# Dummy matmuls behind the first attention stage: 97 of 108 taken out of a two-layer perceiver kernel

## The chip, the core and the metric

The kernel runs on one core of one Trainium2 chip. Its engines have their own instruction streams and meet only at semaphores: TensorE (PE, its weight loads are shown as PEld), VectorE (DVE), ScalarE (ACT), GpSimd (POOL) and SyncE (SP, which issues all transfers here). The metric is the device time of one execution in microseconds, the median of several runs. All times in the text are microseconds from the first instruction of the profiled execution, unless they are durations. TensorE's clock has two levels, 2.4 and 1.2 GHz; the profile gives the granted share as 1.00 or 0.50, and a stretch with both lies between.

## The reference

Six blocks follow each other on x of 4 x 64 rows of 256, each with a layer norm ahead of it and a residual behind it:

```python
x = x + cross_attention_16_heads(ln(x), ctx, ctx, mask)   # stage a, 1024 keys for each batch
x = x + self_attention_16_heads(ln(x)) with ALiBi         # stage b, 64 keys
x = x + experts(ln(x))            # stage d: router, argmax, 8 experts of 704 hidden
x = x + cross_attention_8_heads(ln(x), ctx)               # stage c, 1024 keys
x = x + latent_attention_16_heads(ln(x))                  # stage e: scores * decay, softmax
x = x + routed_attention(ln(x)) + dense_attention(ln(x))  # stage f: rotary, causal, 8 + 8 heads
```

All of it is float32; the kernel splits most large products into a high and a low part.

## The kernel before

The 256 rows of x are two tiles (t = 0, 1) of 128. The order of each engine's work is written out by hand, and nothing is reordered by a scheduler: an instruction waits at its semaphore, and all that stands behind it on that engine waits with it. The stages run in the order a, b, d, c, e, f; in c the stage e of tile 0 is woven in, and e of tile 1 follows it alone.

Within a stage the path goes back and forth between engines. A layer norm is DVE (statistics, L1608 to L1619) with POOL (the power -0.5, L422), then PE transposes (`norm_transposes`, L524), then an ACT copy to `xnT`. In stage b the scores go to DVE and ACT for a softmax (`normalise`, L1773), PE transposes the probabilities (L721), ACT and DVE copy them out of PSUM (L1747), PE multiplies them with the values (64x32 pieces), DVE merges the heads (L1691, L1692), and `out_proj` on PE ends the stage. Stage d picks an expert for each row on DVE (L1789 to L1814), and PE then gathers the rows with a product of `choose` and `xn_parts`, behind which it reads a register and branches (L880, L881). In stage e of tile 1 DVE multiplies the scores by a decay (L1959) while POOL splits the weights of stage f (L485, L488). Stage f has the projections for queries and keys (`wqk`, 48 matmuls), a top-8 selection and a rotation on DVE (L2040 to L2066), transposes (L1163), scores of 64x64 pieces, a softmax of four blocks (n = 0 to 3), transposes of these (L1215), values of 64x64 pieces, and a last `out_proj` of 32 recorded matmuls.

Where PE would wait for another engine, the program puts dummy matmuls ahead of the wait. They read constants, write a PSUM bank that is free then, and nobody reads what they write:

```python
def keep_clock(n, free_bank):
    for _ in range(n):
        mm(bank(free_bank), warm_w, warm_x, True, True)   # 128 columns of weights, 512 moving, bf16
```

The calls are: L664, L670 and L678 at the end of stage a (11 matmuls in all); L692, L714, L737 in b (2, then 8 and 6, then 2); L520 (6), L749 (4) and L758 (7) in d; L1055 (6) ahead of c; L1122 (6), L1124 (2), L1129 (20) and L1135 (2) in e of tile 1; L1139 (6) ahead of f's layer norm; L1211 (6 each ahead of three of the four groups of transposes) and L1223 (1 in each of the two tiles' values) in f.

Of the kernel before, what the change touches and what calls it, by code (L numbers as in the profile page):

```python
# [87 lines left out]
def build(nc, d):  # L88

    with ExitStack() as ctx:  # L90
# [172 lines left out]
        def bank(n):  # L263
            return ps[:, n, :]
# [64 lines left out]
        def keys_before(i):  # L329

            return sum(n < 4 for _, n in PIECES[:i])
# [163 lines left out]
        def _(pe):  # L495
            def mm(out, lhsT, rhs, start, stop, **kw):
                return nc.tensor.matmul(out, lhsT, rhs, start=start, stop=stop, **kw)  # L497
# [13 lines left out]
            def keep_clock(n, free_bank):  # L511


                for _ in range(n):
                    mm(bank(free_bank), warm_w, warm_x, True, True)

            def norm_transposes(layer, tiles=range(TT)):

                if layer == 2:
                    keep_clock(6, 5)  # L520
                for t in tiles:
                    pe.wait_ge(xn_ready, LN_AT[layer, t])
                    for c in range(KC):
                        last = nc.tensor.transpose(bank(LN_BANK[layer, t])[:, c * P:(c + 1) * P], xn[:, t, c * P:(c + 1) * P], ident)  # L524
                    last.then_inc(xnT_psum, 1)
# [157 lines left out]
            def self_attention():  # L683

                def penalties(b):

                    mm(bank(4 + b), ident, alibi, True, False)

                penalties(0)
                penalties(1)  # L690
                norm_transposes(1)
                keep_clock(2, 3)  # L692
                pe.wait_ge(wb_in, 16)
                pe.wait_ge(cst_in, 16)
                pe.wait_ge(small_in, 48)
                pe.wait_ge(xnT_ready, TT * 2)
                projT(1, wk_b).then_inc(sm_k, 1)
                for m in range(2):
                    for c in range(KC):
                        last = mm(bank(2 - 2 * m)[:, 0:T], wq_b[:, c, m * P:(m + 1) * P], xnT[:, c, :], c == 0, c == KC - 1)  # L700
                    last.then_inc(sm_q, 1)
                penalties(2)
                penalties(3)
                pe.wait_ge(sm_qr, 2)
                pe.wait_ge(sm_kr, 2)

                for b in range(B):
                    for m in range(2):
                        last = mm(bank(4 + b)[:, m * T:(m + 1) * T], qblk[:, m, b, :, :], kblk[:, m, b, :, :], False, m == 1)
                    last.then_inc(sm_sc, 1)  # L710
                projN(3, wv_b).then_inc(sm_v, 1)
                for t in range(TT):

                    keep_clock(8 if t == 0 else 6, 1 + t)  # L714
                    pe.wait_ge(sm_prob, 2 * (t + 1))
                    if t:
                        pe.wait_ge(sm_vr, 1)
                    for m in range(2):
                        for j in range(4):
                            at = ((t * 2 + m) * 4 + j) * P  # L720
                            last = nc.tensor.transpose(bank(2 * t + m)[:, j * P:(j + 1) * P], flatw[:, at:at + P], ident)  # L721
                        last.then_inc(sm_pT, 1)
                for t in range(TT):

                    pe.wait_ge(sm_pTr, t + 1)
                    pe.wait_ge(sm_pTr2, t + 1)
                    for m in range(2):
                        for u in range(2):
                            for j in range(4):
                                g = (t * 2 + m) * 4 + j  # L730
                                p = 4 * m + j
                                last = mm(bank(4 + 2 * t + u)[32 * j:32 * j + 32, m * P:(m + 1) * P],
                                          sval[u * S:(u + 1) * S, t, p * 32:(p + 1) * 32],
                                          flatT[u * S:(u + 1) * S, g * P:(g + 1) * P], True, True,
                                          tile_position=(u * S, 32 * j))
                    last.then_inc(sm_o, 1)
                keep_clock(2, 3)  # L737
                out_proj(1, wo_b, 2, oT, 0, ready=lambda t: pe.wait_ge(sm_oT, 2 * (t + 1)))

            self_attention()  # L740
# [5 lines left out]
                for c in range(KC):  # L746
                    last = mm(bank(0)[:, t * E:(t + 1) * E], xnT[:, c, t * P:(t + 1) * P], route_d[:, c, :], c == 0, c == KC - 1)
            last.then_inc(lg_ready, 1)
            keep_clock(4, 5)  # L749
            pe.wait_ge(rank_const, 1)  # L750
            pe.wait_ge(oh_ready, 1)

# [2 lines left out]
            mm(tally, before16[:], onehot16[:, 1:4, :].rearrange("p t e -> p (t e)"), True, False)  # L755
            mm(tally, ones16[:], onehot16[:, 0:3, :].rearrange("p t e -> p (t e)"), False, False)
            mm(tally[:, 2 * E:3 * E], ones16[:], onehot16[:, 1, :], False, True).then_inc(rank_psum, 1)
            keep_clock(7, 5)  # L758

            def experts_compact():  # L760

# [290 lines left out]
            def e_out(t):  # L1052
                out_proj(4, wo_e, 2, oT, ready=lambda t: pe.wait_ge(sm_oT, 4 + 2 * (t + 1)), tiles=[t])

            keep_clock(6, 5)  # L1055
            norm_transposes(3, [0])
            pe.wait_ge(wq_c_in, 32)
            c_project(0)
# [60 lines left out]
                pe.wait_ge(c_oT, PAIRS_C - 1 + r // 2)  # L1119
                last = mm(dst, oT[:, r, P:2 * P], wo_c[:, r, :], False, r == PAIR8 - 1)  # L1120
            last.then_inc(y_ready, 1)
            keep_clock(6, 4)  # L1122
            norm_transposes(4, [1])
            keep_clock(2, 4)  # L1124
            e_queries_keys(1)
            e_scores(1, 0)
            e_scores(1, 1)
            e_values_in(1)
            keep_clock(20, 6)  # L1129
            e_transposes(1, 0)  # L1130
            e_transposes(1, 1)
            pe.wait_ge(xnT_ready, LN_AT[5, 0])
            e_values(1, 0)
            e_values(1, 1)
            keep_clock(2, 3)  # L1135
            e_out(1)


            keep_clock(6, 5)  # L1139
            norm_transposes(5, [1])  # L1140
            pe.wait_ge(xnT_ready, TT * 6)
            for c in range(KC):
# [64 lines left out]
            f_values(1)  # L1207
            pe.wait_ge(f_vr, 4)
            for n in range(4):
                if n:  # L1210
                    keep_clock(6, 0)  # L1211
                pe.wait_ge(sm_prob, 8 + n + 1)
                for r in range(PAIR8):
                    g = n * PAIR8 + r
                    last = nc.tensor.transpose(bank(4 + n)[:, r * P:(r + 1) * P], flatw[:, g * P:(g + 1) * P], ident)  # L1215
                last.then_inc(f_pT, 1)
            for t in range(TT):

                pe.wait_ge(sm_pTr, 4 + t + 1)
                pe.wait_ge(sm_pTr2, 4 + t + 1)  # L1220
                for kind in range(2):
                    if kind:
                        keep_clock(1, 4 + 2 * t)  # L1223
                    for r in range(PAIR8):
                        for u in range(2):
                            for e in range(2):
                                g = (t * 2 + kind) * PAIR8 + r
                                h = 2 * r + e
                                at = (kind * PAIR8 + r) * S
                                last = mm(bank(2 * t + u)[e * D64:(e + 1) * D64, at:at + S],  # L1230
                                          val_f[u * S:(u + 1) * S, t, kind * INNER + h * D64:kind * INNER + (h + 1) * D64],
                                          flatT[u * S:(u + 1) * S, g * P + e * S:g * P + (e + 1) * S], True, True,
                                          tile_position=(u * S, e * D64))
                last.then_inc(f_o, 1)
# [950 lines left out]
```

## Time and profile before

| what | value |
|---|---|
| runs of the kernel | 469.49, 471.37, 474.92 us; median 471.37 |
| profiled execution | 476.1 us, of which 474.3 are the span from the first to the last instruction |
| mean granted clock of the span | 0.96 |
| PE / DVE / ACT / POOL busy | 89% / 53% / 44% / 20% of the span |
| recorded dummy matmuls | 97 of 108 (128x512, bf16; some records are missing) |

A row of the timeline reads: start, length, engine, line, operation, output from inputs, sizes, type, count, and in brackets the idle time ahead of it and whom it waited for. A float32 matmul stands as two records, a transpose and an fp32r matmul as one. A row of windows gives the length of a stretch, each engine's busy time in it, the granted clock, and the share and rate of the DMA.

### The profile page before, as it was taken

The numbers are of one execution on the slowest core, as the hardware profiler recorded it, in microseconds if no ns is written. First come the engines' busy times: TensorE is split into PE (matmuls) and PEld (weight loads), VectorE is DVE, ScalarE is ACT, GpSimd is POOL, SyncE is SP. The second block draws the span as 40 slices with busy tenths as digits, with TensorE's granted clock in tenths as the row PEclk, the third lists the DMA queues.
The fourth block names the chain that finished last, engine by engine and source line by source line (L and its number), as shares of the span: only waits on it lengthen the run. The fifth ranks groups of instructions, "written<-read, shape, count | busy, mean of one in ns | idle before, by whom it ended". The sixth has DMA issues, their size and how long they took to land.

```text
span 474.3 us, 8293 instructions
## 1 busy us (share of the span) xinstructions
PE 420.5 (89%) x3384; PEld 319.8 (67%) x3395; DVE 252.1 (53%) x482; ACT 208.7 (44%) x477; POOL 94.3 (20%) x72
## 2 busy tenths in 40 slices
PE   8699899999988988899798999999999973697996
PEld 4478787787876654555586888789887751364865
DVE  4656665666545485232647434444555349586471
ACT  2356565475543452211247346545475212143551
POOL 2140120400002002000217640081012069040000
PEclk9889999999999998999999999999999998598799
DMA  7502009100001996050872002002000170000000
GB/s 226 199 1 90 2 3 407 59 1 0 2 13 80 389 418 223 3 176 15 301 325 89 2 1 88 1 1 88 2 1 1 43 312 0 0 2 0 2 1 23
DMA packets 6682, 42.63 MB, mean 90 GB/s; under 512 B 817, under 2 KB 1457, under 8 KB 3826
## 3 DMA queue, kind: packets, MB, share of 16 engines
q1 hardware_dynamic: 6642, 42.06, 23.3%
q8 instruction: 29, 0.48, 0.4%
q14 instruction: 11, 0.09, 0.1%
HBM read 41.80 MB, written 0.26 MB: 89 GB/s over the span
## 4 chain that ended last, share of the span: by engine, by line
PE 68%; DVE 22%; ACT 5%; issue 3%; POOL 1%; DVEq 0%; ACTq 0%
PE ps L497 59%; PE ps L633 3%; DVE work L1672 3%; PE ps L939 2%; DVE wide L1959 2%; DVE nmax L1914 1%; DVE ctxN L1679 1%; PE ps L1163 1%; DVE arena L2048 1%; ACT wide L1353 1%; ACT work L1436 1%; DVE keyS L1624 1%; DVE probT L1672 1%; DVE wide L1763 1%; DVE probT_low L1624 1%
## 5 line engine op out<-in xcount | busy, mean ns | idle before, releaser
L439 POOL TENSOR_TENSOR ctxT_parts<-wide,ctxT_parts 128x512 fp32r<-128x512 f32 x24 | 32.0, 1371 | 100.6 <-DVE ctxT_parts L1629 100.6
L1672 DVE CUSTOM_DVE_ANT_0 work<-ps,fside 128x1024 f32<-128x1024 f32 x24 | 29.3, 1222 | 38.4 <-PE ps L497 38.4
L1250 ACT ACTIVATE ctxN<-ps 128x512 f32<-128x512 f32 (+1 forms) x41 | 24.4, 598 | 52.2 <-PE ps L633 42.9
L497 PE MATMUL ps<-ctxT_parts,qp_high 128*128 128x512 f32 x128 | 38.2, 401 | 0.0
L1914 DVE TENSOR_REDUCE nmax<-ps 128x1 f32<-128x1024 f32 x16 | 19.5, 1221 | 31.7 <-PE ps L497 31.7
L497 PE MATMUL ps<-probT_high,natural 128*128 128x256 f32 x256 | 33.1, 286 | 0.9 <-ACT probT_high L1250 0.9
L497 PEld LDWEIGHTS ps<-probT_high,natural 128*128 128x128 f32 x256 | 31.2, 191 | 3.8 <-issue 3.8
L497 PE MATMUL ps<-cst 128*128 128x512 bf16 (+1 forms) x105 | 31.3, 428 | 0.8 <-issue 0.4
L1250 ACT ACTIVATE arena<-ps 128x512 f32<-128x512 f32 (+2 forms) x31 | 17.9, 576 | 31.9 <-PE ps L497 31.9
L422 POOL TENSOR_TENSOR rstd<-vareps,cst 128x1 f32<-128x1 f32 x12 | 6.9, 576 | 113.5 <-DVE vareps L1610 113.4
L497 PE MATMUL ps<-ctxT_parts,wkv_high 128*128 128x512 f32 x64 | 22.8, 439 | 7.1 <-DVE keyS L1624 4.9
L1287 ACT ACTIVATE work<-work,nmax 128x1024 f32<-128x1024 f32 x24 | 27.6, 1151 | 2.6 <-DVE nmax L1672 2.4
L1624 DVE TENSOR_TENSOR probT_low<-ps,probT_high 128x512 fp32r<-128x512 f32 x32 | 20.5, 682 | 13.1 <-ACT probT_high L1250 13.1
L497 PE MATMUL ps<-keyS,qop 32*128 32x512 f32 x192 | 27.1, 413 | 0.0
L633 PE MATMUL ps<-cst,work 128*128 128x128 f32 x192 | 25.8, 277 | 1.3 <-DVE ctxN L1679 1.3
L497 PEld LDWEIGHTS ps<-ctxT_parts,qp_high 128*128 128x128 f32 x128 | 23.2, 188 | 4.8
L633 PEld LDWEIGHTS ps<-cst,work 128*128 128x128 f32 x192 | 21.0, 141 | 8.0 <-issue 7.6
L1250 ACT ACTIVATE probT_high<-ps 128x512 fp32r<-128x512 f32 x32 | 17.3, 594 | 16.3 <-PE ps L939 16.3
L497 PE MATMUL ps<-wkv_high,ctxT_parts 128*128 128x256 f32 x128 | 22.1, 296 | 2.4 <-DVE keyS L1624 2.2
L1679 DVE COPY ctxN<-ps 128x512 f32<-128x512 f32 x32 | 22.0, 686 | 3.2 <-PE ps L633 2.7
L1436 ACT ACTIVATE work<-ps,nmax 128x1024 f32<-128x1024 f32 x16 | 17.8, 1115 | 10.7 <-DVE nmax L1914 10.7
L1250 ACT ACTIVATE xnT<-ps 128x256 f32<-128x256 f32 x12 | 4.6, 384 | 39.8 <-PE ps L524 39.8
(247 smaller groups left out, 898.6 us busy)
## 6 DMA issues: line engine op xcount, KB each, us to landing
ring<-in_experts SPq DMA_DIRECT2D x3, 2176.0 KB, 11.0
wide<-in_experts SPq DMA_DIRECT2D x3, 2176.0 KB, 17.5
wide<-in_ctxT SPq DMA_DIRECT2D x6, 1024.0 KB, 5.2
arena<-in_experts SPq DMA_DIRECT2D x2, 2176.0 KB, 10.4
ring<-in_w_f SPq DMA_DIRECT2D x2, 2048.0 KB, 9.7
ring<-in_ctxN SPq DMA_DIRECT2D x3, 1024.0 KB, 9.2
wide<-in_ctxT SPq DMA_DIRECT2D x4, 512.0 KB, 6.2
wide<-in_w_e SPq DMA_DIRECT2D x1, 1088.0 KB, 14.3
```

Source lines behind the costliest of these rows:

```text
L439: ins = nc.gpsimd.tensor_tensor(ctxT_parts[:, b % 2, 0, c, at], ctxT[:, b % 2, 0, c, at], ctxT_parts[:, b % 2, 1, c, at].bitcast(F32), ALU ...
L497: return nc.tensor.matmul(out, lhsT, rhs, start=start, stop=stop, **kw)
L633: last = nc.tensor.transpose(bank(4 + n // 4)[:, n % 4 * P:(n % 4 + 1) * P], work_a[u % 4][:, n * P:(n + 1) * P], ident)
L939: last = nc.tensor.transpose(bank(4 + n // 4)[:, n % 4 * P:(n % 4 + 1) * P], work[:, u % 3, n * P:(n + 1) * P], ident)
L1250: return nc.scalar.activation(out, in_, ACT.Copy, **kw)
L1287: nc.scalar.activation(work_a[u % 4], work_a[u % 4], ACT.Exp, bias=nmax[:, u:u + 1], scale=-1.0, accum_out=rsum[:, u:u + 1]).then_inc(exp_ ...
L1436: nc.scalar.activation(work[:, u % 3, :], banks(2 * (u % 2), 2), ACT.Exp, bias=nmax[:, u:u + 1], accum_out=rsum[:, u:u + 1]).then_inc(c_p, 1)
L1624: return nc.vector.tensor_tensor(out, in_, high.bitcast(F32), ALU.subtract)
L1672: nc.vector.tensor_tensor_reduce(out=work_a[u % 4], in0=banks(2 * (u % 2), 2), in1=fside[:], scale=-1.0, scalar=BIG, op0=ALU.add, op1=ALU. ...
L1679: nc.vector.tensor_copy(probT4[:, u % 4, 4:8, :].rearrange("p n r -> p (n r)"), bank(5)).then_inc(pT_up, 1)
L1914: nc.vector.tensor_reduce(nmax[:, u:u + 1], banks(2 * (u % 2), 2), AX, ALU.max, negate=True).then_inc(c_max, 1)
L1959: link(nc.vector.tensor_tensor(dst, dst, decay.unsqueeze(1).broadcast_to([P, 8, S]), ALU.mult))
```

## The change

Fourteen calls of `keep_clock` go; the function and the calls at the end of stage a stay. No wait, no transfer, no other instruction and no order is changed, so that PE goes straight to the wait in each place. The compiled program has 97 matmuls (and their weight loads) less on PE, and the same rows on the other engines.

```diff
@@ -516,8 +516,6 @@
 
             def norm_transposes(layer, tiles=range(TT)):
 
-                if layer == 2:
-                    keep_clock(6, 5)
                 for t in tiles:
                     pe.wait_ge(xn_ready, LN_AT[layer, t])
                     for c in range(KC):
@@ -689,7 +687,6 @@
                 penalties(0)
                 penalties(1)
                 norm_transposes(1)
-                keep_clock(2, 3)
                 pe.wait_ge(wb_in, 16)
                 pe.wait_ge(cst_in, 16)
                 pe.wait_ge(small_in, 48)
@@ -711,7 +708,6 @@
                 projN(3, wv_b).then_inc(sm_v, 1)
                 for t in range(TT):
 
-                    keep_clock(8 if t == 0 else 6, 1 + t)
                     pe.wait_ge(sm_prob, 2 * (t + 1))
                     if t:
                         pe.wait_ge(sm_vr, 1)
@@ -734,7 +730,6 @@
                                           flatT[u * S:(u + 1) * S, g * P:(g + 1) * P], True, True,
                                           tile_position=(u * S, 32 * j))
                     last.then_inc(sm_o, 1)
-                keep_clock(2, 3)
                 out_proj(1, wo_b, 2, oT, 0, ready=lambda t: pe.wait_ge(sm_oT, 2 * (t + 1)))
 
             self_attention()
@@ -746,7 +741,6 @@
                 for c in range(KC):
                     last = mm(bank(0)[:, t * E:(t + 1) * E], xnT[:, c, t * P:(t + 1) * P], route_d[:, c, :], c == 0, c == KC - 1)
             last.then_inc(lg_ready, 1)
-            keep_clock(4, 5)
             pe.wait_ge(rank_const, 1)
             pe.wait_ge(oh_ready, 1)
 
@@ -755,7 +749,6 @@
             mm(tally, before16[:], onehot16[:, 1:4, :].rearrange("p t e -> p (t e)"), True, False)
             mm(tally, ones16[:], onehot16[:, 0:3, :].rearrange("p t e -> p (t e)"), False, False)
             mm(tally[:, 2 * E:3 * E], ones16[:], onehot16[:, 1, :], False, True).then_inc(rank_psum, 1)
-            keep_clock(7, 5)
 
             def experts_compact():
 
@@ -1052,7 +1045,6 @@
             def e_out(t):
                 out_proj(4, wo_e, 2, oT, ready=lambda t: pe.wait_ge(sm_oT, 4 + 2 * (t + 1)), tiles=[t])
 
-            keep_clock(6, 5)
             norm_transposes(3, [0])
             pe.wait_ge(wq_c_in, 32)
             c_project(0)
@@ -1119,24 +1111,19 @@
                 pe.wait_ge(c_oT, PAIRS_C - 1 + r // 2)
                 last = mm(dst, oT[:, r, P:2 * P], wo_c[:, r, :], False, r == PAIR8 - 1)
             last.then_inc(y_ready, 1)
-            keep_clock(6, 4)
             norm_transposes(4, [1])
-            keep_clock(2, 4)
             e_queries_keys(1)
             e_scores(1, 0)
             e_scores(1, 1)
             e_values_in(1)
-            keep_clock(20, 6)
             e_transposes(1, 0)
             e_transposes(1, 1)
             pe.wait_ge(xnT_ready, LN_AT[5, 0])
             e_values(1, 0)
             e_values(1, 1)
-            keep_clock(2, 3)
             e_out(1)
 
 
-            keep_clock(6, 5)
             norm_transposes(5, [1])
             pe.wait_ge(xnT_ready, TT * 6)
             for c in range(KC):
@@ -1207,8 +1194,6 @@
             f_values(1)
             pe.wait_ge(f_vr, 4)
             for n in range(4):
-                if n:
-                    keep_clock(6, 0)
                 pe.wait_ge(sm_prob, 8 + n + 1)
                 for r in range(PAIR8):
                     g = n * PAIR8 + r
@@ -1219,8 +1204,6 @@
                 pe.wait_ge(sm_pTr, 4 + t + 1)
                 pe.wait_ge(sm_pTr2, 4 + t + 1)
                 for kind in range(2):
-                    if kind:
-                        keep_clock(1, 4 + 2 * t)
                     for r in range(PAIR8):
                         for u in range(2):
                             for e in range(2):
```

## Rows read from the trace of the kernel before

**Rows 1.** The chain that ended last, shares of the span by engine.
```profile
PE 68%; DVE 22%; ACT 5%; issue 3%; POOL 1%; DVEq 0%; ACTq 0%
```

**Rows 2.** PE's timeline in stage a, two waits without dummies.
```profile
13.57 0.73 PE L497 MATMUL ps<-ctxT_parts,wkv_high 128*128 128x512 f32 x2 [1.83 <-DVE ctxT_parts L1643]
...
24.12 0.94 PE L497 MATMUL ps<-ctxT_parts,wkv_high 128*128 128x512 f32 x2 [2.34 <-DVE keyS L1624]
```

**Rows 3.** Windows: busy time of each engine, granted clock, DMA.
```profile
14.20:17.60 3.40, 2.98 (x11) 2.09 (x10) 1.95 (x4) 0.60 (x1) 1.17 (x1) 0.50 1.01 412
...
185.00:188.60 3.60, 3.34 (x12) 1.04 (x11) 2.92 (x16) 0.66 (x2) 0.33 (x1) 0.54 0.58 247
...
406.00:417.00 11.00, 9.20 (x53) 4.91 (x54) 4.12 (x12) 0.90 (x2) 0.55 (x1) 0.50 0.00 0
...
434.00:444.00 10.00, 10.00 (x100) 8.02 (x99) 5.72 (x11) 2.59 (x5) 0.00 (x0) 0.50 0.01 2
```

**Rows 4.** PE's timeline in stage b.
```profile
166.00 1.89 PE L497 MATMUL ps<-wide,xnT 128*128 128x256 f32 x8
...
170.71 1.09 PE L721 MATMUL ps<-cst,work 128*128 128x128 f32 x8 [1.09 <-DVE work L1773]
...
173.46 1.09 PE L721 MATMUL ps<-cst,work 128*128 128x128 f32 x8 [0.36 <-DVE work L1773]
174.48 0.67 PE L497 MATMUL ps<-probT,ctxN 64*32 64x128 f32 x32
...
177.31 1.13 PE L497 MATMUL ps<-wide,oT 128*128 128x256 f32 x4
```

**Rows 5.** PE's timeline in stage e, tile 1.
```profile
406.25 1.97 PE L1035 MATMUL ps<-cst,wide 128*128 128x128 f32 x8 [11.10 <-DVE wide L1773]
...
411.78 2.07 PE L497 MATMUL ps<-wide,oT 128*128 128x256 f32 x4 [0.35 <-DVE oT L1692]
```

**Rows 6.** Timeline where stage d gathers its rows.
```profile
187.89 0.48 DVE L1814 TENSOR_SCALAR choose<-cst,position 128x512 fp32r<-128x512 f32 x1
188.64 2.21 PE L497 MATMUL ps<-choose,xn_parts 128*128 128x512 f32 x8
```

**Rows 7.** PE's timeline between stages d and c.
```profile
232.08 1.24 PE L497 MATMUL ps<-cst 128*128 128x512 bf16 x5
233.96 0.44 PE L524 MATMUL ps<-cst,xn 128*128 128x128 f32 x2 [0.63 <-DVE xn L1619]
```

**Rows 8.** DVE and POOL in stage e, tile 1.
```profile
388.92 4.51 POOL L488 TENSOR_TENSOR wqk_low<-ring,wqk_high 128x2048 fp32r<-128x2048 f32 x1
...
389.87 4.11 DVE L1959 TENSOR_TENSOR wide<-wide,cst 128x512 f32<-128x512 f32 x1
```

**Rows 9.** Timeline of stage f from the router to the second tile's scores.
```profile
417.47 1.03 PE L497 MATMUL ps<-xnT,w_route 128*8 128x256 f32 x4 [0.47 <-ACT xnT L1250]
...
433.04 2.74 PE L1163 MATMUL ps<-cst,wide 128*128 128x128 f32 x16 [3.42 <-DVE wide L2066]
...
438.66 3.68 PE L497 MATMUL ps<-wide 64*64 64x64 f32 x64
...
440.31 0.69 DVE L2066 TENSOR_TENSOR wide<-ctxN 128x512 f32<-128x512 f32 x1
442.27 2.94 PE L1163 MATMUL ps<-cst,wide 128*128 128x128 f32 x16
...
448.96 2.08 PE L497 MATMUL ps<-wide 64*64 64x64 f32 x64
```

**Rows 10.** Timeline of stage f's end.
```profile
459.30 0.69 DVE L1773 TENSOR_TENSOR work<-work,rinv 128x512 f32<-128x512 f32 x1
...
460.08 0.63 PE L1215 MATMUL ps<-cst,work 128*128 128x128 f32 x4
460.74 0.69 PE L497 MATMUL ps<-probT,ctxN 64*64 64x64 f32 x32
...
464.54 7.17 PE L497 MATMUL ps<-ring,arena 128*128 128x256 f32 x32 [0.74 <-issue]
```

## The prediction

> **What bounds the kernel now.** I read the chain that ended last first: two thirds of it is PE and most of the rest DVE [rows 1]. PE is the bound, but behind stage a it is a bound that keeps handing over: PE works, DVE and ACT answer, PE works again. So what an edit on PE costs has to be read place by place. The dummy matmuls stand in just those hand-overs. The second view is PE's timeline at each of the fourteen calls: is there idle time behind the dummies, or do they push the work behind them? In stage b both groups of transposes still wait 1.09 and 0.36 us for DVE behind the dummies [rows 4]; ahead of stage c PE waits 0.63 us [rows 7]; in stage f the last group of transposes starts at 460.08, right behind DVE's product, which ends at 459.99 [rows 10]. So nearly all dummies lie in time that PE would have spent waiting. By themselves they cost little; what they buy is the clock, and the third view is the granted clock by windows.
>
> What the rows show of the clock: in stage a PE waited 1.83 us at 13.57 and 2.34 us at 24.12, without dummies [rows 2], and the clock was at the low level directly behind each (0.50 from 14.20 to 17.60 [rows 3]). It was low from 185 to 188.6, behind a stretch in which PE had only two pairs of short transposes, a router product of 8 columns and some dummies; from 406 to 417, behind 11.10 us of waiting [rows 5]; and from 434 to 444, behind 3.42 us of waiting [rows 9]. So waits of about two us take the clock away here, and so does a longer stretch of thin work.
>
> What the low level costs: four records of the output product took 2.07 us against 1.13 [rows 5, 4], eight transposes 1.97 against 1.09 [rows 5, 4], 64 small pieces 3.68 against 2.08 [rows 9]. That is 1.8 times each, so of a slow stretch full of PE work 0.45 is lost. How long dense work runs before the clock is back: work started at 13.57, and the clock was back by 17.6; it started at 411.78, and the clock was back at 417 [rows 2, 3, 5]. That is 4.0 and 5.2 us; I take 4.3, so a dense stretch that begins slow loses 4.3 x 0.45 = 1.9 us, between 1.5 and 2.5.
>
> **The change part by part.** 97 dummies go, and nothing else moves. Calls in which neither the wait nor the clock changes come to nothing: L692 and L737 (two dummies each, with dense work on either side, and the work behind waits for ACT or DVE), L520 and L749 (thin work anyway, the low level comes here already), L1135 and L1139 (the clock is low there with them, and they end as their wait does).
>
> Stage b (L714). The projection ends at 167.89, the transposes start at 170.71, the second group at 173.46 [rows 4]. Without dummies PE idles 2.82 us, works 1.09, and idles 1.66. By the waits in stage a the clock falls here, nearly for certain. Then on the path: the second transposes +0.88 (1.97 against 1.09); the first tile's values, which now stand late behind them, +0.5 (0.67 x 0.77); the output product, dense from there, +1.9. Sum **+3.3**, between 1.5 (the clock falls late or is back early) and 4.0.
>
> Stage d (L758). The low level comes here in the trace as well, and the seven dummies brought the clock back at about 188.3, just ahead of the gather [rows 3, 6]. Without them the gather runs slow. It can start earlier: `choose` is complete at 188.37 while PE began at 188.64 [rows 6], and its first half, four of the eight matmuls, may start some 0.4 us before that. Eight matmuls at the low level take 1.7 us more than the 2.21; with the earlier start +0.7 remains, and the eight transposes behind it add 0.9 (as in b). The clock may return on the way, or only in the experts. **+1.5**, between 0.3 and 3.4 (a further 1.9).
>
> Ahead of stage c (L1055). The wait becomes 1.24 + 0.63 = 1.9 us [rows 7], with thin work behind it: of the length that took the clock away at 13.57, if just so. I give it 0.6. If it falls, the projections of c behind it, on the path, lose about 2.0. **+1.2**, between 0 and 2.5.
>
> Stage e of tile 1 (L1122, L1124, L1129). Waits of two us open here as well, so that the transposes, the projections and the first scores run slow: up to 3.1 us later. But DVE's multiply by the decay starts at 389.87 and lasts 4.11 us, where its likes of the same size take 0.69 [rows 8, 9]; it ends 0.55 us behind POOL's instruction, which ends at 393.43 [rows 8]. POOL hangs on a transfer, not on PE. So DVE has 393.43 - 389.87 = 3.56 us of slack, and the delay is hidden: **0**. If that cover were gone by some tenths, the multiply would wait for POOL's next instruction; the second and third multiply then follow one POOL instruction later each, and the third finds POOL done, which limits the loss to about 1.5. The 20 dummies of L1129 change nothing: 11.10 us of waiting behind them take the clock anyway.
>
> Stage f, start. The clock stays low to the layer norm in both kernels, but in the profile the dummies of L1139 had it back at 417.0; now the router's product (1.03 us) runs slow, +0.9, and DVE's selection and rotation, the bound up to 433, shift with it. The 48 projection matmuls start slow too, and here a loss is a gain: PE ends them about 1.2 us later against DVE, so its wait of 3.42 us [rows 9] shrinks to about 2.2 and the clock has a fair chance to hold through 434 to 444, where it was low. Worth: the first transposes 2.74 against 2 x 1.09, the scores 3.68 against 2.08; then the rotation of the second tile, which ended at 441.00, is late next, by 0.55 earlier, so that the second transposes start at 440.5 for 442.27 and last 2.2 for 2.94 [rows 9]: -2.5. Together **-1.6**, between -2.0 and +0.9 (the clock falls all the same).
>
> Stage f, end (L1211, L1223). The four groups of transposes are half a us each, and DVE sets their pace at 1.8 us. Without dummies that is thin work for 6 us, and I expect the clock low before the last group. On the path: last transposes +0.4; four groups of 32 value pieces at 0.69 x 0.77, +2.1; the two dummies between them, -0.4 (464.54 - 0.74 - 460.74 = 3.06 us for what takes 4 x 0.67); the last output product, 7.17 us dense, +1.9 [rows 10]. Sum **+4.0**, between 2.0 and 5.0.
>
> Sum: 3.3 + 1.5 + 1.2 + 0 - 1.6 + 4.0 = +8.4 us. Against its own execution that is 476.1 + 8.4 = 484.5. That execution is 4.7 us above the median, and has in stage a two slow stretches which need not come in each run, so I set the sum on the median: 471.4 + 8.4 = **479.8 us**.
>
> The Trainium skill speaks against these losses: TensorE: Matmul & The Clock Gate, section "Why this matters for your kernels", asks that no idle gap beyond a certain length be left between bursts of matmuls, and each gap that the change opens in b, d, c and f is shorter than the one it names. By that rule the clock would hold and the sum would be the first rival's. This case's trace does not agree: it fell behind gaps of 1.83 and 2.34 us.
>
> **The rivals.** *The clock holds* through the opened waits. Then only the dummies' own cost goes: 0.3 in d (188.64 - 188.37), 0.4 in f's values, and, if f keeps its clock at 434, up to 2.5: 468 to 471 us, not slower. For it: the opened gaps are short. Against it: the falls in stage a. It decides if PE's waits of 1.7 to 2.8 us with thin work between them leave the clock alone. *Only one of the two large places falls* (b or the end): half the work there is kept, about +4.5, 476. *More falls:* the clock returns later than in the rows, c falls for certain, and e's delay passes its slack of 3.56: +2.0, +0.8, +1.5 on top, up to 486. *The change does nothing*, because the removed calls never ran: excluded, since 97 are recorded and the compiled program lacks their like.
>
> **How the numbers follow.** Forecast (479.8, from 475.5 to 485) 0.68; the clock holds 0.10; only one place 0.10; more falls 0.12. The range has to leave out 0.2 at most: it drops the clock holding and part of the two others, 474 to 487. The three runs before spread by 0.6% to either side, so 1% (4.7 us) is about what tells a difference. Slower by over 1% (above 476.1): most of the forecast, the worse case and half of the one place, 0.82. Within 1%: the rest of these and most of the clock holding, 0.15. Faster: the clock holds and f gains in full, 0.03.
>
> **What would show it.** In the profile after: a granted clock of 0.50 in stage b from the second transposes (1.97 us for 8) into the output product; the gather in d at 3.5 us or more; the decay multiply in e still ending half a us behind POOL's instruction; the stretch behind the rotation at 1.00, its scores 2.1 us; the last groups of transposes and the values at 0.50, the last output product 9 us for 7.17. It would be wrong if the transposes in b took 1.09 us, or if the end of f kept its clock.

## The result, and the profile after

The changed kernel takes 479.14 us (median of four runs, 477.60 to 482.05). The kernel before, on the same chip, takes 471.99 us (median of four, 469.49 to 474.92). The ratio is 1.0156 with an interval of 1.0079 to 1.0233: slower, by 7.15 us between the medians (forecast: 479.8 us).

The profiled execution after took 482.05 us, with a span of 480.2 and a mean granted clock of 0.915, against 476.1, 474.3 and 0.96. Its page shows PE busy for 86% of the span and no dummy of the fourteen calls; the chain that ended last is the same mix as in [rows 1], since PE and DVE still hand over to each other. In the second line each digit is the granted clock of a fortieth of the span, and the dips are new at the fifteenth to seventeenth digits, which are stages b and d.

```profile
PE 68%; DVE 22%; ACT 6%; issue 3%; POOL 1%; DVEq 0%; ACTq 0%
...
PEclk9989999999999955799999999999999986578789
```

The windows after, with columns as in [rows 3]. The low level holds from b's first transposes through all of d up to the experts (170.0 to 197.3), where before it lasted from 185 to 188.6. It covers the restart of stage c (239 to 242), the two rotations in f (439.7 to 449.9, as before) and a piece of the end of f (463.6 to 470.4).

```profile
170.00:176.60 6.60, 4.88 (x77) 3.42 (x75) 4.58 (x11) 1.31 (x3) 0.00 (x0) 0.50 0.97 411
176.60:183.20 6.60, 6.38 (x12) 3.35 (x12) 2.53 (x10) 0.00 (x0) 0.55 (x1) 0.50 0.15 56
183.20:197.30 14.10, 8.61 (x31) 6.72 (x31) 5.74 (x24) 3.95 (x8) 2.06 (x3) 0.50 0.44 160
239.00:242.00 3.00, 3.00 (x17) 3.00 (x18) 1.69 (x3) 0.00 (x0) 2.17 (x3) 0.56 1.00 423
...
439.70:449.90 10.20, 10.20 (x101) 8.22 (x99) 5.60 (x11) 2.68 (x5) 0.00 (x0) 0.50 0.01 2
463.60:470.40 6.80, 5.68 (x136) 4.94 (x136) 4.06 (x8) 1.66 (x3) 0.00 (x0) 0.50 0.01 2
```

PE's timeline after in stages b and d answers to [rows 4] and [rows 6]. The wait ahead of the first transposes is 2.82 us, and the clock falls while they run (1.50 us for eight). The second ones take 1.97, four records of the output product 2.08, d's router product 1.88, the gather 3.75 and the transposes behind it 1.80; the clock is back at 197.28, just ahead of the experts.

```profile
169.43 1.50 PE L717 MATMUL ps<-cst,work 128*128 128x128 f32 x8 [2.82 <-DVE work L1756]
172.18 1.97 PE L717 MATMUL ps<-cst,work 128*128 128x128 f32 x8 [1.26 <-DVE work L1756]
174.08 2.06 PE L497 MATMUL ps<-probT,ctxN 64*32 64x128 f32 x64
176.73 1.22 PE L497 MATMUL ps<-bias,cst 1*128 1x256 f32 x2 [0.59 <-DVE oT L1675]
177.88 2.08 PE L497 MATMUL ps<-wide,oT 128*128 128x256 f32 x4
...
186.82 1.88 PE L497 MATMUL ps<-w_route,xnT 128*128 128x8 f32 x8 [0.47 <-ACT xnT L1233]
...
192.17 3.75 PE L497 MATMUL ps<-choose,xn_parts 128*128 128x512 f32 x8 [1.61 <-DVE choose L1797]
195.72 1.80 PE L869 MATMUL ps<-cst,choose 128*128 128x128 f32 x8
197.45 4.95 PE L497 MATMUL ps<-ring,ctxN 128*64 128x352 f32 x32
```

PE between d and c answers to [rows 7]: the wait of 1.94 us, and behind it 16 projection records at half the clock in 3.40 us.

```profile
237.75 0.44 PE L522 MATMUL ps<-cst,xn 128*128 128x128 f32 x2 [1.94 <-DVE xn L1602]
238.75 3.40 PE L497 MATMUL ps<-xnT,w_hold 128*128 128x128 f32 x16 [0.57 <-ACT xnT L1233]
```

DVE and POOL in stage e of tile 1 answer to [rows 8]: here the decay multiply starts 2.8 us into POOL's instruction instead of 1.0, and still ends 0.55 us behind it (398.93 against 398.39).

```profile
393.89 4.50 POOL L488 TENSOR_TENSOR wqk_low<-ring,wqk_high 128x2048 fp32r<-128x2048 f32 x1
...
396.68 2.25 DVE L1942 TENSOR_TENSOR wide<-wide,cst 128x512 f32<-128x512 f32 x1
```

PE in stage f answers to [rows 9] and [rows 10]: the router at half the clock, a wait of 2.61 us and slow transposes behind it, as before; at the end two slow groups of transposes, values in 3.65 us, and the last output product in its 7.17 us of before.

```profile
422.42 1.87 PE L497 MATMUL ps<-xnT,w_route 128*8 128x256 f32 x4 [0.47 <-ACT xnT L1233]
...
438.83 2.96 PE L1150 MATMUL ps<-cst,wide 128*128 128x128 f32 x16 [2.61 <-DVE wide L2049]
...
464.08 1.12 PE L1200 MATMUL ps<-cst,work 128*128 128x128 f32 x4 [1.16 <-DVE work L1756]
465.84 1.12 PE L1200 MATMUL ps<-cst,work 128*128 128x128 f32 x4 [0.64 <-DVE work L1756]
466.88 3.65 PE L497 MATMUL ps<-probT,ctxN 64*64 64x64 f32 x128
470.46 7.17 PE L497 MATMUL ps<-ring,arena 128*128 128x256 f32 x32
```

To see where the time went, I cut PE's timeline of each profiled execution at the same instructions (b: start of the first probability transposes to the end of the output product; d: from there to the first expert product; c: from the end of d's combine to the first scores of c; and so on). Stretches that are the same in both kernels (128.52 us of c, 8.78 us of f's projections for the values) are left out.

| stretch, us | before | after | difference | forecast |
|---|---|---|---|---|
| b | 9.42 | 13.68 | +4.26 | +3.3 |
| d, to the experts | 13.27 | 14.34 | +1.07 | +1.5 |
| d, experts and combine | 38.60 | 38.36 | -0.24 | 0 |
| ahead of c | 8.56 | 9.94 | +1.38 | +1.2 |
| e of tile 1, to f's router | 48.38 | 48.11 | -0.27 | 0 |
| f, router to the second transposes' end | 27.73 | 28.58 | +0.85 | -1.6 |
| f, last softmax, values, product | 16.98 | 17.91 | +0.93 | +4.0 |

That is +7.98. Before had 0.74 us of idle time ahead of the last product for which the profile names no releaser [rows 10], and after 0.07 of overlap there: -0.81, and +7.17 is left. Stage a, which no edit touches, was 1.3 us shorter in the execution after, with one slow stretch instead of two, so that the last product ends 5.9 us later (477.63 against 471.71).

### The profile page after: what moved, and what is told of

Its sections match the earlier page's. It is cut to its first block, busy times and chain, and to the rows that moved or that the text cites. A ratio compares the mean times of both kernels' runs of the same rounds, so it can differ in the third digit from the quotient of the medians.

```text
span 480.2 us, 8110 instructions
## 1 busy us (share of the span) xinstructions
PE 413.5 (86%) x3298; PEld 320.4 (67%) x3298; DVE 250.2 (52%) x482; ACT 209.0 (44%) x477; POOL 94.3 (20%) x72
## 4 chain that ended last, share of the span: by engine, by line
PE 68%; DVE 22%; ACT 6%; issue 3%; POOL 1%; DVEq 0%; ACTq 0%
PE ps L497 58%; PE ps L631 3%; DVE work L1655 3%; PE ps L932 2%; DVE nmax L1897 1%; DVE ctxN L1662 1%; DVE wide L1942 1%; PE ps L1150 1%; DVE arena L2031 1%; ACT wide L1336 1%; ACT work L1419 1%; ACT work L1336 1%; DVE keyS L1607 1%; DVE probT L1655 1%; DVE wide L1746 1%
## 5 line engine op out<-in xcount | busy, mean ns | idle before, releaser
L497 PEld LDWEIGHTS ps<-keyS,qop 32*128 32x128 f32 x192 | 17.3, 188 | 6.2 <-issue 1.9
```

## The experiments

Times spread by 1% and more from run to run, so the stretches of a profile say where, and the ratios say how much. The table gives the stretches of the profiled executions.

| kernel | b | ahead of c | f: wait of PE ahead of the first transposes | f: first to second transposes | f: values |
|---|---|---|---|---|---|
| before | 9.42 | 8.56 | 3.42 | 12.17 | 3.06 |
| after | 13.68 | 9.94 | 2.61 | 12.17 | 3.65 |
| thin dummies | 13.69 | 9.78 | 1.91 | 8.82 | 4.36 |
| b's calls kept | 9.43 | 9.78 | 1.62 | 8.82 | 3.02 |
| no calls at the end | 9.44 | 8.55 | 3.41 | 8.81 | 3.69 |
| b's calls removed | 13.68 | 8.55 | 3.44 | 9.58 | 3.05 |
| d's and c's calls removed | 9.43 | 10.12 | 3.42 | 13.21 | 3.06 |
| after, full rows | 10.16 | 11.08 | 1.75 | 8.82 | 2.93 |

**Thin dummies.** Theory: the dummies buy the clock. Rival: what matters is that PE's stream has something in it, or that PE reaches its waits later. All 108 dummies stay, with 8 moving columns instead of 512.

```diff
-        mm(bank(free_bank), warm_w, warm_x, True, True)
+        mm(bank(free_bank)[:, 0:8], warm_w, warm_x[:, 0:8], True, True)
```

> All 108 dummies stay where they were, each with its weight load, but with 8 moving columns for 512. Clock theory (what the dummies buy is TensorE's clock, by dense work in the waits): the clock falls as in the kernel with the calls taken out, 0.50 in stage b from the second transposes on, and the time is 476 to 482 us. Rival (the dummies count only as instructions that keep PE's stream and queue filled): 470 to 474 us, as before.

Measured 481.44 us against 472.67, ratio 1.0212 (1.0137 to 1.0287). PE's timeline of this kernel in b: eight dummies take 0.34 us, PE waits 2.64, and the second transposes and the values are as slow as without any dummy.

```profile
167.33 0.34 PE L497 MATMUL ps<-cst 128*128 128x8 bf16 x8
170.31 1.09 PE L721 MATMUL ps<-cst,work 128*128 128x128 f32 x8 [2.64 <-DVE work L1773]
...
173.07 1.97 PE L721 MATMUL ps<-cst,work 128*128 128x128 f32 x8 [1.53 <-DVE work L1773]
174.97 2.06 PE L497 MATMUL ps<-probT,ctxN 64*32 64x128 f32 x64
```

Stage b takes 13.69 us as in the changed kernel. So it is the work in the dummies that counts: the rival of the filled stream falls. Thin dummies bring PE to its waits as early as none do, so this run alone does not test the other half of the rival, that PE comes later; but the instructions behind the waits are themselves slower, 1.97 us for 1.09, where the granted clock is 0.50, and coming early or late does not change that.

**Which place pays: b kept, b alone, d and c alone, the end alone.** Four kernels remove a part of the fourteen calls each.

```text
 b's calls kept:             the change, but L692, L714 and L737 stay
 b's calls removed:          before, without L692, L714 and L737
 d's and c's calls removed:  before, without L520, L749, L758 and L1055
 no calls at the end:        before, without L1211 and L1223
```

> The changed kernel with the calls of stage b (L692, L714, L737) put back. If stage b is the largest term (+4.3 us by the milestones of the two profiles), the time comes back by about 4 us, to 475, the second transposes in b take 1.09 us for 8, and the clock in b stays 1.00. If the loss is spread over all places in equal parts, or the order of runs decides it, it stays above 477.

Measured 473.74 us against 472.67, ratio 1.0022 (0.9984 to 1.0061): with b's eighteen dummies back, what is left of the loss can't be told from nothing. The output product in b is fast again (four records in 1.13 us), and d pays as it does after (the gather takes 3.51).

> The kernel before without the calls of stage b alone. If stage b is the main term by itself: +4.3 us in b (from the first probability transposes to the end of the output product 13.7 us for 9.4), nothing elsewhere as the dummies of d bring the clock back, 475 to 477 us. If b's loss was only so large because the other calls were gone too, b costs 2 us or less.

Measured 476.04 us against 472.27, ratio 1.0058 (1.0022 to 1.0095), which is 1.0 to 4.5 us. In the profile stage b pays all of its 4.26 us. PE's timeline of this kernel at the hand-over to d shows what d's dummies are worth: the output product is slow to its end, the clock is back at 186.93 in the midst of the six dummies, and the transposes behind them are fast.

```profile
183.79 2.08 PE L497 MATMUL ps<-wide,oT 128*128 128x256 f32 x4
185.66 2.09 PE L497 MATMUL ps<-cst 128*128 128x512 bf16 x6
187.59 0.42 PE L524 MATMUL ps<-cst,xn 128*128 128x128 f32 x2
...
194.23 2.19 PE L497 MATMUL ps<-choose,xn_parts 128*128 128x512 f32 x8
```

> The kernel before without the calls of stage d and ahead of c alone (L520, L749, L758, L1055). By the two profiles: from the end of b's product to the start of the gather +0.6, gather to experts +0.5, and ahead of c +1.4 if the clock falls in the wait of 1.94 us there: 0.5 to 2.5 us in all, 473 to 475. Rival (the loss in d and c was carried over from b, where the clock had fallen): 0 to 0.3 in the same stretches.

Measured 473.88 us against 474.29, ratio 1.0004 (0.9952 to 1.0056). The stretches pay +0.56 up to the gather, +0.62 from there to the experts and +1.56 ahead of c, with b at its 9.43, so the loss in d is not carried over from b; but the median does not show their 2.7 us (0.57%), which lie just above the end of its interval.

> The kernel before without the calls at the end of stage f alone (L1211, L1223). By the prediction's term +4.0 us (476); by the profile after, where the last output product ran at full clock, +0.1 to +1 us (472 to 473). The stretch from the end of the values' last copies to the end tells it: the last output product takes 7.2 us if the clock is back ahead of it, about 9 if it is not.

Measured 474.43 us against 472.67, ratio 1.0042 (0.9998 to 1.0087). PE's timeline of this kernel at the end: only the last group of transposes and the values are slow, and the last product, which starts at 459.93, has the clock back at 460.84.

```profile
453.49 0.65 PE L1213 MATMUL ps<-cst,work 128*128 128x128 f32 x4 [1.15 <-DVE work L1769]
455.25 1.12 PE L1213 MATMUL ps<-cst,work 128*128 128x128 f32 x4 [1.11 <-DVE work L1769]
456.30 3.69 PE L497 MATMUL ps<-probT,ctxN 64*64 64x64 f32 x128
459.93 7.61 PE L497 MATMUL ps<-ring,arena 128*128 128x256 f32 x32
```

Transposes +0.4, values +0.6, product +0.4: +1.4 us, where the prediction had +4.0 and the expectation by the profile after 0.1 to 1.

**Is stage e hidden?** DVE's multiply ends with POOL's instruction in both kernels ([rows 8] and their answer above). To take that cover away, POOL is held until e's softmax is done; then the same without e's five calls.

```diff
+            pool.wait_ge(sm_prob, 8)
             pool.wait_ge(wqk_in, 16)
```

> The kernel before, all dummies kept, but POOL's four instructions on stage f's weights start only when the softmax of stage e's second tile is done. Cover theory: DVE's three multiplies then take 0.7 us each, and the wait of 11.1 us ahead of stage e's transposes shrinks by about 10; the weights come late, so that the whole is some 10 us slower, 481 us or more. It is the base for the next run. From the end of c's output product to e's transposes: about 14.5 us instead of 25.7.

> The same late POOL, without stage e's calls (L1122, L1124, L1129, L1135, L1139). Cover theory (POOL's instructions hid the loss of the clock in e): now the transposes, the projections and the scores at the low level show, and the same stretch gets 1.5 to 3 us longer than in the run with the dummies. Rival (the stretch is DVE's and ACT's own time, no cover is needed): it stays within 0.4 us of it.

One run each, 473.95 and 470.68 us, which tells nothing by itself; the stretch does. DVE's multiplies take 0.69 us each without POOL beside them. PE's timelines, with e's calls and then without them: from the end of c's output product to the transposes are 16.06 us (396.37 - 380.31) and 17.47 (395.06 - 377.59).

```profile
379.18 1.13 PE L498 MATMUL ps<-wide,oT 128*128 128x256 f32 x4 [0.38 <-ACT oT L1251]
...
396.37 1.08 PE L1036 MATMUL ps<-cst,wide 128*128 128x128 f32 x8
```

```profile
376.46 1.13 PE L498 MATMUL ps<-wide,oT 128*128 128x256 f32 x4 [0.38 <-ACT oT L1246]
...
395.06 1.97 PE L1036 MATMUL ps<-cst,wide 128*128 128x128 f32 x8 [4.23 <-DVE wide L1769]
```

Without POOL in the way the calls are worth 1.41 us, in one execution of each and a little less than expected; with POOL beside it, the stretch to e's transposes does not move (37.16 before, 36.89 after). So the cover is shown, and the rival (within 0.4 us) falls. What I missed is the other side: holding POOL was to cost 9 us or more, and one run shows no such cost. The transposes of e came 9.6 us earlier (27.59 us behind the end of the stretch of 128.52 us, against 37.16), and about as much went back, but not to the weights: f's layer norm needs a power from POOL, which now stood behind POOL's four instructions, as DVE's timeline with POOL held and all calls in place shows.

```profile
415.04 0.41 DVE L1620 TENSOR_SCALAR xn<-x,meanvar,rstd 128x256 f32<-128x256 f32 x1 [12.01 <-POOL rstd L422]
```

PE waits 12.51 us there, and f's router starts 47.89 us behind the stretch of 128.52, against 48.38 before.

**More dummies instead of fewer.** If dense work in the waits buys the clock, dummies that fill the remaining waits should gain. The first kernel fills stage e and f's wait; the second also stage a's two waits, the layer norm ahead of c, and the short gaps of d and e. The comments in the cuts are mine and name what the cuts leave out; `warm_up` is the dummy matmul of the kernel's start.

```diff
-            keep_clock(20, 6)
+            keep_clock(68, 6)                # stage e
...
+            pe.wait_ge(f_qkr, 4)
+            keep_clock(15, 0)
             f_transposes(0)
```

```diff
+                if i == 1:
+                    warm_up(4, 0)            # stage a, and 10 ahead of the second batch's first piece
                 kv_piece(i)
...
+            keep_clock(2, 5)                 # behind the transposes of d; 4 -> 8 at L749
...
+            keep_clock(6, 3)                 # ahead of e's values; 6 -> 10, 2 -> 5, 6 -> 10 at L1122, L1135, L1139
```

> The kernel before with 48 more dummies in stage e's long wait (20 to 68) and 15 in the wait ahead of stage f's first transposes. Clock theory: the low level from 400 to 417 and from 434 to 444 goes; eight transposes in e 1.09 us for 1.97, values 0.67 for 1.26, output product 1.13 for 2.07, f's scores 2.1 for 3.7: about 2.7 us in e and 2.5 in f, 465 to 468 us. Rival (the waits are DVE's and the clock behind them hides elsewhere): 471 to 473, and slower if the dummies overrun their wait.

> The kernel with more dummies, and further ones in stage a's two waits (4 and 10), in d's thin stretch (2 and 4 more) and in e's tail (4, 6, 3 and 4 more). Clock theory: no stretch at 0.50 remains but perhaps one, stage a gains about 2 us, d about 0.5, e about 1, 464 to 467 us. Rival (waits are overrun by dummies, which then delay the work behind them): no gain over the kernel with more dummies, 468 or more.

The first: 468.83 us against 472.67, ratio 0.9920 (0.9876 to 0.9963), a little less than expected. The second: 467.66 us against 472.27, ratio 0.9895 (0.9839 to 0.9951), faster than both kernels of this case. It misses the 464 to 467 us expected, and the intervals of the two overlap, so a gain of the second over the first is not shown. PE's timeline in stage e of the second: 68 dummies over the wait, and transposes, output product and router all at the fast level.

```profile
387.04 14.84 PE L497 MATMUL ps<-cst 128*128 128x512 bf16 x68
402.27 1.10 PE L1040 MATMUL ps<-cst,wide 128*128 128x128 f32 x8 [0.39 <-DVE wide L1781]
...
406.73 1.13 PE L497 MATMUL ps<-wide,oT 128*128 128x256 f32 x4 [0.19 <-DVE oT L1700]
...
411.23 1.03 PE L497 MATMUL ps<-xnT,w_route 128*8 128x256 f32 x4 [0.47 <-ACT xnT L1258]
```

Its mean clock is 0.996, and what is left slow inside the work is one stretch behind f's first rotation (431.8 to 435.2), though PE had no long wait there. So in this execution the clock had no more than about 0.4% of the span left to give.

**POOL's weight split moved.** On top of that kernel, POOL does only the first of its four instructions in e, and the other three behind the softmax, with the power of f's layer norm among them; PE gets 24 more dummies ahead of its wait for the weights. The loop over the two halves is written out for this (cut):

```diff
+            split_high(0)
+            pool.wait_ge(sm_prob, 8)
+            split_low(0)
             rstd_of(5, [1])
+            split_high(1)
+            split_low(1)
```

> The kernel with still more dummies, with POOL's work on stage f's weights cut in two: its first instruction at once, the other three behind stage e's softmax and the power of f's layer norm between them; 24 dummies in the wait for the weights. Cover theory: DVE's multiplies take 0.7 us, e's transposes start 10 us earlier, of which the late weights take back 2 to 4: 458 to 463 us. Rival (f starts by the weights and not by x, as in the run with all four late): no faster than the kernel with still more dummies, 466 or more.

Measured 469.33 us, ratio 0.9907 (0.9871 to 0.9942): no gain over the kernel it builds on. The transposes of e come 9.2 us earlier (27.57 for 36.82), and all of it goes back. The timelines of POOL, DVE and PE show where: the layer norm's last step, 0.41 us elsewhere, is held until POOL's instruction ends, and the stretch from the router to the end of the projections grows from 12.16 to 19.32 us.

```profile
400.57 4.49 POOL L485 TENSOR_TENSOR wqk_high<-ring,cst 128x2048 fp32r<-128x2048 f32 x1
400.64 4.57 DVE L1636 TENSOR_SCALAR xn<-x,meanvar,rstd 128x256 f32<-128x256 f32 x1 [0.67 <-POOL rstd L422]
405.14 4.77 POOL L490 TENSOR_TENSOR wqk_low<-ring,wqk_high 128x2048 fp32r<-128x2048 f32 x1
408.23 6.60 PE L505 MATMUL ps<-cst 128*128 128x512 bf16 x24
...
424.12 0.68 DVE L2083 TENSOR_TENSOR wide<-ctxN 128x512 f32<-128x512 f32 x1
425.81 3.19 PE L505 MATMUL ps<-cst 128*128 128x512 bf16 x14
428.83 1.91 PE L1178 MATMUL ps<-cst,wide 128*128 128x128 f32 x16
```

That growth is not the weights' doing, which are ready at 409.91 (their other operand is at 410.18): PE is in its 24 dummies, and the projections start at 414.48. The 15 dummies ahead of f's first transposes overrun as well: the rotation ends at 424.80, 2.0 us earlier than in the kernel it builds on, and the transposes start at 428.83, 2.0 us later (each counted from the end of the stretch of 128.52 us). So this run tells only what the move gives with these dummies; what it would give with fewer is not shown.

**Full rows.** In b the clock stayed low through the whole output product. A third of its matmuls are bias products of one row; this kernel replaces them, in the changed kernel, by a repeat of a product of 128 rows, so that b lacks its bias.

```diff
-    mm(dst, const("ones")[0:1, :], bias[0:1, bias_at * D:(bias_at + 1) * D], True, False)
+    mm(dst, src[:, 0, t * P:(t + 1) * P], w[:, 0, :], True, False)   # in stage b alone
```

> The changed kernel, with the two bias matmuls of one row in stage b's output product each replaced by a repeat of that product's first matmul of 128 rows (so the sum of b lacks its bias and has one chunk twice). Instruction count and output size stay. Theory: the clock does not come back within the 6.4 us of that product because a third of its matmuls have one row; with full rows it comes back inside it, and b, from its first probability transposes to the end of the product, takes 12.0 to 13.2 us for 13.68. Rival: the low level stays through the product all the same (the short pieces and the wait ahead of it decide): 13.6 to 13.8 us, with the four product records at 2.07 us. The one time of the kernel then tells nothing more, since a single run spreads by 1%: 476 to 482 us by either.

One run, 475.40 us. Stage b takes 10.16 us, but not for the reason that was to be tried: PE's timeline shows the clock falling sooner, so that the first transposes are slow already, and the records of the clock have it back at 176.14, just ahead of the product.

```profile
169.10 1.81 PE L720 MATMUL ps<-cst,work 128*128 128x128 f32 x8 [2.82 <-DVE work L1759]
...
173.75 2.05 PE L497 MATMUL ps<-probT,ctxN 64*32 64x128 f32 x64
176.40 2.86 PE L497 MATMUL ps<-wide,oT 128*128 128x256 f32 x12 [0.60 <-DVE oT L1678]
```

The edit stands behind that point, so it can't have done it. The question of the one-row matmuls stays open; what the run does show is that the same wait of 2.82 us can cost b 4.3 us or much less.

## Why the prediction was right and wrong

The time was met within 0.7 us, but two of its steps failed with opposite signs, and a third was mis-sized. Their errors are +1.0 in b, +2.5 at f's start and -3.1 at f's end, and nearly cancel: that the clock falls and costs time was foreseen, that the total came so close is luck.

**Stage b, +3.3: the mechanism right, the size too small** (+4.26 in three profiles: after, the thin dummies, b's calls removed). The step that was mis-sized is the last of its terms, the output product at +1.9 by "4.3 us of dense work bring the clock back". It took 6.38 us (176.73 to 183.11) where it takes 3.43 with the clock (178.22 to 181.65 with b's calls kept): +2.95, slow from end to end. The full-rows kernel shows the other end: there the work ahead of the product had already brought the clock back, and b paid about 1.3 us (10.16 - 9.42, plus the 0.57 by which that product without its bias is shorter, 2.86 against 3.43). So b can cost a little less than the lower bound of 1.5, and the upper bound of 4.0 was too low.

**Stage d, +1.5: the size met, by luck in part.** The gather and its transposes ran slow as forecast, together 2.3 us longer (3.75 for 2.21, 1.80 for 1.03). But only +0.52 of that shows, since PE's idle time of 1.69 us behind them, which I had not looked for, is gone after. The other +0.55 of the +1.07 lies ahead of the gather, where I had put L520 and L749 at nothing because "the low level comes here already": before, it came at 184.9, behind the router product, and after, the router product is slow itself (1.88 for 1.06). PE's timeline of the kernel before at these places:

```profile
183.60 1.06 PE L497 MATMUL ps<-w_route,xnT 128*128 128x8 f32 x8 [0.47 <-ACT xnT L1250]
...
193.41 4.95 PE L497 MATMUL ps<-ring,ctxN 128*64 128x352 f32 x32 [1.69 <-issue]
```

The kernel without d's and c's calls, whose b is fast, shows the same split (+0.56 and +0.62).

**The layer norm ahead of c, +1.2: right in its mechanism**, at +1.38. The sum was a chance of 0.6 times 2.0 us; the clock fell in all five kernels without that call's dense dummies, and cost 1.2 to 2.5 us there.

**Stage e, 0: right**, and for the reason given: the multiply ends with POOL's instruction in either kernel, and with POOL held until later the same calls are worth 1.41 us. The Trainium skill, SBUF - State Buffer, section "SBUF: two separate sides", describes the port pair that DVE and GpSimd share as an exclusive lock for the whole of an instruction; the rows agree, with multiplies of 2.25, 3.56 and 4.11 us that end 0.55 us behind POOL, and 0.69 us without it.

**Stage f, start, -1.6: failed**, at the step "its wait of 3.42 us shrinks to about 2.2 and the clock has a fair chance to hold". The router cost +0.84 as forecast (0.9), but the clock was back 1.7 us into the projections, so these took only 0.8 us longer, the wait shrank to 2.61 us, and the clock fell behind it at 439.63: the end of my range, +0.9, and not its middle. The mechanism itself does exist: in the thin, b-kept and full-rows kernels the wait shrank to 1.91, 1.62 and 1.75 us, the clock held, and the stretch from the router to the second transposes' end took 25.22 to 25.23 us, against 27.73 before and 28.58 after. But a shorter wait is not its only condition. With the whole wait of 3.41 us the clock held in the kernel without calls at the end, and that stretch took 24.38 us. Like for like, then, the change costs +0.85 here whether the clock holds or falls, and I booked as its gain what before also gets in some executions.

**Stage f, end, +4.0: failed**, at the steps "four groups of 32 value pieces, +2.1" and "the last output product, 7.17 us dense, +1.9". Measured were +0.6 (the forecast, net of the two dummies, is +1.7) and 0. The clock did fall ahead of the last groups (from 463.52), but was back at 470.35, with the last product. My error was to charge the way back twice: I let the 64x64 values run slow and began the count of dense work behind them, while the clock came back during them or early in the product, which took 7.14 to 7.61 us in the five kernels named next. In the five kernels without these calls' dense dummies (after, thin, b kept, no calls at the end, full rows) transposes, values and product together cost 0.2 to 1.9 us, all below my lower bound of 2.0.

**The base.** Set on its own execution the sum was 484.5, where the profile after has 482.05; its measured sum of +7.17 agrees with the 7.15 between the medians.

**The rivals.** *The clock holds* is excluded, by the ratio and by the windows. The Trainium skill, TensorE: Matmul & The Clock Gate, section "Why this matters for your kernels", asks that gaps above a certain length be avoided; the waits of 2.82, 1.94 and 2.61 us behind which the clock fell here are shorter than that, so the measurement decides against it as a safe limit. *Only one of the two large places falls* comes nearest to what the stretches show, b alone being large, but at a price for b that I had not given it. *More falls* is right in two of its three parts: the clock came back later in b, and fell ahead of c; e's delay did not pass its slack.

**What stays open.** What makes the clock fall or hold behind the same wait (3.41 to 3.44 us in f gave stretches of 8.81, 9.58, 12.17 and 13.21 us); whether one-row matmuls slow its return; whose the 0.74 us ahead of before's last product were (it stood in no other kernel but one, with 0.29). The parts measured alone (+0.58%, 0.0% and +0.42%) add up to less than the whole (+1.56%), though within their intervals.

## What to carry to other kernels

Dummy matmuls in a wait are to be judged by the dense work behind them: ahead of an output product, a gather or a projection they saved 1 to 4 us each in the stretches here, and in a wait whose end another engine's lock sets they saved nothing. They have to fit the wait as well: in the run with POOL's split moved, two sets of dummies outlasted their waits by some 4 us each. Count the way back to the full clock once, from the first work that keeps PE busy, and give its cost a wide range: the same wait cost 1.3 and 4.3 us here. Before moving a hidden wait, look for what stands behind it: the kernels that brought stage e forward by 9 us gave it back, to a layer norm queued behind POOL's work, to DVE steps held by POOL, and to dummies that overran.

## What the runs showed of the hardware

- Dummies with 8 moving columns did not keep the clock (0.92 on the mean against 0.96, and 481.44 us against 472.67), though as many were issued.
- The clock fell with waits of 1.94 us (ahead of c) and 1.70 us (ahead of d's first transposes with d's and c's calls removed, 0.69 us for 0.44), and rose through work of very different kinds: during six dummies in b's wake (186.93), right behind 64x32 pieces (176.14, the full-rows kernel), but neither by the same pieces nor by 6.38 us of the output product in the changed kernel.
- A DVE step with a single tensor operand (L1636, 128x256, float32) is held by a POOL instruction as well as one with two: 4.57 us instead of 0.41. A step of the same kind that reads PSUM was not: 0.68 us (L1956, 128x512) with POOL at work in the kernel before.
